# Latent attention's causal mask moved from TensorE products to a GpSimd select, new orders of work, and filler products in TensorE's idle spots

## What was changed

The latent scores no longer get mask products. After the exponentials of a masked group are written, GpSimd sets the entries above the diagonal to zero in place (`mk`), and the value product waits for that. The rotation of a quad on GpSimd becomes three tasks, so that others may go between. The plan's simulation lets VectorE tasks named in `PORT` and all GpSimd tasks take turns. Where the simulation has TensorE idle for over 0.9 us (0.6 us ahead of short tasks), it puts products into a free bank that nothing reads, one for each 0.24 us of the gap less 0.35 us. Five more of them stand between the two plans. Costs, priorities and weights of both plans are new, and so is the order of the tasks.

```diff
+IDLE, SHORT, FILL = 0.9, 0.6, 0.24
...
 # Plan: new values in COST, ORDER and WISH of both plans, among them
+    PORT = {"exl", "ewl", "scl", "gwl", "mup", "krot", "krl"}
...
-                need = [x]
+                cut = self.LATENT and masked(ph, g)
+                need = [add("POOL", "mk", ("mk", n, ph, g), x) if cut else x]
...
             if kind == "sc":
-                return ((0.66 if self.LATENT else 0.23)
-                        + 0.08 * len(steps) * masked(task[2], group_of_step(*task[2:4])))
+                return 0.66 if self.LATENT else 0.23 + 0.08 * len(steps) * masked(task[2], group_of_step(*task[2:4]))
...
+        if kind == "mk":
+            return 0.66 * len(group_pieces(*task[2:4]))
...
                 if e == "PE":
+                    if t - stopped > (IDLE if task[0] in self.MODE or task[0] in ("bld", "eu", "up", "ed", "turn") else SHORT):
+                        taken = {x for r in self.held for x in self.banks(r)}
+                        bank = min((x for x in range(8) if x not in taken), key=lambda x: (since.get(x, 0.0), x), default=None)
+                        if bank is not None:
+                            room_at = max(stopped, since.get(bank, 0.0))
+                            self.warm[task] = (bank, self.last_owner.get(bank), int((t - room_at - 0.35) / FILL))
...
+                if e == "POOL" or (e == "DVE" and task[0] in self.PORT):
+                    c += max(0.0, port - t)
+                    port = t + c
...
-            r = add("POOL", "rot", ("rot", n), r, old)
+            for j in range(3):
+                r = add("POOL", "rot", ("rot", n, j), r, old)
...
-            diag = masked(ph, group_of_step(ph, i))
+            diag = masked(ph, group_of_step(ph, i)) and not lat
...
-                pe.wait_ge(sig["exp"], c("exp", n, ph, min(2 * g + 1, LASTS[ph])))
+                if lat and masked(ph, g):
+                    pe.wait_ge(sig["mk"], c("mk", n, ph, g))
+                else:
+                    pe.wait_ge(sig["exp"], c("exp", n, ph, min(2 * g + 1, LASTS[ph])))
...
+            if task[0] == "mk":
+                n, ph, g = task[1:]
+                pool.wait_ge(sig["exp"], c("exp", n, ph, min(2 * g + 1, LASTS[ph])))
+                for _, off, _ in group_pieces(ph, g):
+                    square = PR[:, group(n, ph, g) % NPR, :, off:off + P]
+                    ins = pool.affine_select(out=square, in_=square, compare_op=ALU.is_ge, fill=0.0, base=0,
+                                             pattern=[[0, QUAD], [1, P]], channel_multiplier=-1)
+                ins.then_inc(sig["mk"], 1)
+                return
...
+        def pe_warm(pe, plan, c, task):
+
+            to, owner, n = plan.warm[task]
+            if n > 0 and owner is not None:
+                pe_room_free(pe, c, owner)
+            for _ in range(n):
+                pe.matmul(bank(to), idA[:, 0, :], pick[:, :], start=True, stop=True)
...
 # pe_first and pe_late, ahead of each task
+                if task in plan.warm:
+                    pe_warm(pe, plan, c, task)
...
 # pe_late, at its start
             pe.wait_ge(sig["cmc"], 2)
+            pe.wait_ge(sig["exp"], counter(False)("exp", NN - 1, *LAST_SC))
+            pe.wait_ge(sig["red"], counter(False)("red", NN - 1, 1, LASTU[1]))
+            for _ in range(5):
+                pe.matmul(bank(0), idA[:, 0, :], pick[:, :], start=True, stop=True)
```

More of the change, by code:

```diff
@@ L111 @@
     SINGLES = (4, 5, 6, 7)
-    COST = {"turn": 0.2, "proj": 1.9, "m4": 0.25, "ct": 0.27, "crow": 1.2, "den": 0.72, "ev": 0.58, "ln": 0.63,
+    COST = {"turn": 0.2, "proj": 1.9, "m4": 0.2, "ct": 0.27, "crow": 1.2, "den": 0.72, "ev": 0.58, "ln": 0.63,
             "rx": 0.63, "on": 1.27, "add": 0.68, "qk": 1.75, "qkh": 1.02, "qkl": 1.22, "val": 1.9, "vc": 1.02, "vs": 0.5,
-            "put": 7.0, "egb": 2.7, "exh": 0.6, "exl": 0.69, "ewh": 0.68, "ewl": 0.69, "eu": 1.28, "eg": 0.68, "eh": 0.75,
-            "et": 1.3, "ed": 0.87, "eup": 0.75, "mean": 0.87, "cen": 0.69, "sq": 0.63, "var": 0.87, "vln": 0.65, "vex": 0.63,
+            "put": 7.0, "egb": 2.7, "exh": 0.6, "exl": 0.69, "ewh": 0.62, "ewl": 0.66, "eu": 1.3, "eg": 0.61, "eh": 0.69,
+            "et": 1.3, "ed": 0.87, "eup": 0.69, "mean": 0.87, "cen": 0.69, "sq": 0.63, "var": 0.87, "vln": 0.65, "vex": 0.63,
             "scl": 0.75, "rlg": 4.6, "ro": 0.34, "rxp": 0.31, "rrk": 0.8, "rtp": 0.48, "gd": 0.4, "cmc": 0.6, "cmp": 2.0}
@@ L119 @@
     MODE = {"sc": 1, "un": 1, "pv": 2}
[L120 to L125, removed]
[3 rows of a table removed]
+    PORT = {"exl", "ewl", "scl", "gwl", "mup", "krot", "krl"}
+    ORDER = {"ACT": ("eg", "vc", "rxp", "exh", "ewh", "cmc", "ev", "qkh", "exp", "rx", "vln", "ln", "vex", "sq"),
+             "DVE": ("ro", "exl", "cen", "ewl", "qkl", "eup", "add", "m4", "ct", "red", "den", "scl", "eh"),
+             "POOL": ("et", "on", "vs"),
+             "SP": ("gd", "crow", "put", "egb")}
+    WISH = {"scm": 2, "unm": 2, "leadm": 6, "upm": 2, "bldm": 2, "sc": 2, "sc1": 1, "un0": 1.9, "un2": 2.85,
[3 rows of a table added]
     def __init__(self):
@@ L333, in simulate @@
         self.slot, self.owner_before = {}, {}
+        self.warm, since, stopped = {}, {}, 0.0
         self.held, self.last_owner = dict(self.at_first), {x: o for r, o in self.at_first.items() for x in self.banks(r)}
@@ L341, in simulate @@
         left = len(self.needs)
-        pending = []
+        pending, port = [], 0.0
         t = 0.0
@@ L347, in simulate @@
                     back[s] = max(seen[x] for x in self.frees[own])
+                    since.update((x, back[s]) for x in self.banks(s))
                     del self.held[s]
@@ L390, in simulate @@
                 free[e] = t + c
+                if e == "PE":
+                    stopped = t + c
                 seen[task] = t + c + self.LAND.get(task[0], 0.12 if e == "PE" else 0.03)
@@ L463 @@
     COST = dict(Plan.COST, **{
[L464 to L467, removed]
[4 rows of a table removed]
+        "ve0": 0.63, "scb": 0.49, "ff": 1.27, "xqh": 0.6, "xql": 1.3, "wqh": 1.2, "wql": 1.4, "key": 0.98, "km": 1.4,
+        "ksw": 1.4, "kh": 0.6, "kl": 0.69, "krot": 1.22, "krh": 1.02, "krl": 1.22, "kput": 2.4, "val": 1.85, "rlg": 3.65, "vc": 0.3,
+        "bld": 1.31, "bt": 1.22, "swp": 1.46, "rot": 2.36, "rotd": 1.22, "roth": 1.02, "rotl": 1.22, "lath": 1.02,
+        "latl": 1.22, "put": 4.8, "lg": 0.98, "rt": 0.19, "rex": 0.25, "gtr": 0.4, "gtc": 0.68, "gs": 0.5,
[4 rows of a table added]
         "fup": 0.7, "tr": 0.5, "wl1": 4.5, "wl2": 1.2, "cp": 0.69, "st": 0.6})
@@ L475 @@
              "vln": "exp", "vex": "exp", "ve0": "exp", "rex": "exp", "de": "exp", "dl": "exp", "dx": "exp"}
[L476 to L487, removed]
+    ORDER = {"ACT": ("ev", "eg", "sq", "roth", "krh", "vln", "ewh", "rxp", "sg", "kh", "vex", "si", "ge", "exh", "vc",
+                     "dx", "rex", "exp", "dl", "ve0", "lath", "th", "ab", "ln", "xp", "xh", "de", "xqh", "gwh", "wqh",
+                     "rx"),
+             "DVE": ("ro", "exl", "eh", "gtc", "scl", "den", "cen", "ct", "ewl", "scb", "hf", "krot", "m4", "rt", "eup",
+                     "cv", "dt0", "gt", "mup", "bd", "kl", "oup", "st3", "mya", "cp", "bt", "krl", "wql", "rotl", "dts",
+                     "latl", "fup", "ksw", "swp", "scn", "km", "st2", "add", "rotd", "red", "fya", "gwl"),
+             "POOL": ("mk", "pct", "on", "mk", "pbt", "rot", "ff", "xql", "et", "xl", "psg"),
+             "SP": ("wl2", "egb", "wl1", "crow", "put", "gd", "st", "kput")}
@@ L489, in build @@
+    WISH = {"scm": 3, "unm": 2, "leadm": 3, "upm": 3, "bldm": 3, "sc": 2.04, "sc1": 1.24, "un0": 1.98, "un2":
+            2.39, "lead": 4, "un1": 1.05, "une": 1.17, "pv3": 0.82, "ahead": 3, "pv": 2.84, "qk": -1.92, "vl":
+            8.18, "proj": 9.87, "ed": 1, "mean": -0.05, "eu": 1.13, "eu1": 0.05, "mode": 0.46, "bldf": -2.69,
+            "bld2": 3.15, "bld": 2.15, "up": -0.36, "dn": 2.88, "short": -0.61}
     def build(self):
@@ L517, in turned @@
     def turned(n):
-        return ("rotl", n) if n in FAST else ("rot", n)
+        return ("rotl", n) if n in FAST else ("rot", n, 2)
     def prologue(self, kk, b):
@@ L676, in cost @@
         if task[0] == "cv" and task[2]:
-            return 1.2
+            return 1.9
         return super().cost(task)
@@ L1765, in room_turned @@
             else:
-                eng.wait_ge(sig["rot"], 3 * c("rot", n))
+                eng.wait_ge(sig["rot"], c("rot", n, 2))
         def put_landed(eng, n):
@@ L2311, in pool_late @@
                 elif kind == "rot":
-                    n, = args
-                    pool.wait_ge(sig["swp"], c("swp", n))
-                    put_landed(pool, n - 1)
+                    n, j = args
                     b0 = BT[:, 0:2, :]
                     hi, lo = two(STG[:, 0, :]), two(STG[:, 1, :])
[L2317 to L2320, removed]
+                    if j == 0:
+                        pool.wait_ge(sig["swp"], c("swp", n))
```

(7 more changed lines are left out.)

## The computation

```python
x = x + 0.5 * _L0_ffn_ref(_layernorm(x), ...)      # experts, E = 8
x = x + _L0_attn_ref(_layernorm(x), ...)           # first attention
x = x + 0.5 * _L0_ffn_ref(_layernorm(x), ...)
x = x + 0.5 * _L1_ffn_ref(_layernorm(x), ...)      # latent attention + experts
x = x + _L1_attn_ref(_layernorm(x), ...)           # scan
x = x + 0.5 * _L1_ffn_ref(_layernorm(x), ...)      # latent attention + experts
return x

# inside _L1_ffn_ref, 16 heads, t = 1024
att = jnp.einsum('bhqd,bhkd->bhqk', q, k) / jnp.sqrt(jnp.float32(D))
mask = jnp.tril(jnp.ones((t, t), dtype=bool))
att = jnp.where(mask, att, jnp.float32(-jnp.inf))
att = jax.nn.softmax(att, axis=-1)
y = jnp.einsum('bhqk,bhkd->bhqd', att, v)
```

## The kernel as it stood

| what | value |
|---|---|
| median of 3 runs | 1414.62 us (1412.48 to 1416.68) |
| profiled execution | 1418.79 us, span 1417.0 us |
| TensorE busy | 1325.2 us (94%), 10934 products |
| VectorE busy | 1010.7 us (71%) |
| ScalarE busy | 876.9 us (62%) |
| GpSimd busy | 394.6 us (28%) |
| mean granted TensorE clock | 0.982 |
| mask products of the scores (L1290) | 1536, 1024 of them in the latent attention |
| chain that ended last | TensorE 75%, VectorE 11%, ScalarE 8%, issue 4% |

### One profiled run, no edit

The page is one execution under the profiler, slowest core; times in us unless marked ns, Lnnn a source line. Parts: engine busy times, 40 slices in busy tenths (PEclk is TensorE's granted clock), DMA queues, the critical chain, the costliest instruction groups (busy, mean ns, idle before and its releaser), DMA issues.

```text
span 1417.0 us, 27150 instructions
## 1 busy us (share of the span) xinstructions
PE 1325.2 (94%) x10934; PEld 565.5 (40%) x10934; DVE 1010.7 (71%) x1554; ACT 876.9 (62%) x1124; POOL 394.6 (28%) x317
## 2 busy tenths in 40 slices
PE   7999998989889999989999998989998999999997
PEld 6444333333334444343444343433432334433443
DVE  5444778899915447789887977688878697977635
ACT  5344347788774553366666867766777576675672
POOL 4554420101112555452220332021305033202010
PEclk9999999999999999999999999999998999999998
DMA  6633101000003631011111010010010101101100
GB/s 168 130 61 71 30 9 35 13 2 2 1 1 72 164 60 34 9 24 24 35 24 23 2 24 7 18 35 17 8 23 1 24 12 24 31 8 24 24 2 15
DMA packets 31876, 45.80 MB, mean 32 GB/s; under 512 B 5941, under 2 KB 12789, under 8 KB 31701
## 3 DMA queue, kind: packets, MB, share of 16 engines
q1 hardware_dynamic: 31752, 44.08, 14.7%
HBM read 25.39 MB, written 1.18 MB: 19 GB/s over the span
## 4 chain that ended last, share of the span: by engine, by line
PE 75%; DVE 11%; ACT 8%; issue 4%; DMA 1%; POOL 1%; SPq 0%; ACTq 0%; DVEq 0%; POOLq 0%
PE ps L1283 13%; PE ps L1383 12%; PE ps L1328 8%; ACT PR L1461 6%; PE ps L1249 6%; PE ps L1269 5%; PE ps L1250 5%; PE ps L1251 5%; DVE BM L1551 3%; PE ps L1880 2%; PE ps L1261 2%; PE ps L1347 2%; PE ps L1290 2%; PE ps L1394 2%; PE ps L1395 1%
## 5 line engine op out<-in xcount | busy, mean ns | idle before, releaser
L1461 ACT ACTIVATE PR<-ps 128x1024 f32<-128x1024 f32 x432 | 431.4, 1027 | 204.1 <-PE ps L1290 133.5
L1551 DVE TENSOR_REDUCE BM<-ps 128x2 f32<-128x1024 f32 (+2 forms) x384 | 350.6, 950 | 52.1 <-PE ps L1269 50.7
L1283 PE MATMUL ps<-QS,KS 48*128 48x512 f16 (+7 forms) x2688 | 306.6, 329 | 28.6 <-ACT PR L1461 21.8
L1383 PE MATMUL ps<-PR,VS 128*32 128x512 f32 (+3 forms) x2304 | 232.1, 499 | 2.2 <-ACT PR L1461 1.7
L1283 PEld LDWEIGHTS ps<-QS,KS 48*128 48x128 f16 (+1 forms) x2688 | 108.7, 95 | 199.1 <-ACT PR L1461 87.5
L1269 PE MATMUL ps<-KS,QS 48*128 48x128 f16 (+2 forms) x1728 | 162.6, 274 | 19.0 <-DVE BM L1551 10.9
L1544 DVE TENSOR_REDUCE BM<-ps 128x8 f32<-128x1024 f32 x96 | 116.8, 1220 | 38.7 <-PE ps L1269 37.9
L1269 PEld LDWEIGHTS ps<-KS,QS 48*128 48x128 f16 x1728 | 68.8, 95 | 136.4 <-issue 50.2
L1592 POOL TENSOR_TENSOR OS<-OS,RX 128x512 f32<-128x512 f32 x24 | 31.8, 1327 | 266.9 <-ACT RX L1477 266.9
L1592 POOL TENSOR_TENSOR ON<-OS,RX 128x512 f32<-128x512 f32 x24 | 32.5, 1354 | 260.2 <-ACT RX L1477 260.2
L1249 PE MATMUL ps<-YA,QS 128*128 128x512 f16 x256 | 99.6, 389 | 0.2
(11 more groups left out here) (300 smaller groups left out, 2062.0 us busy)
## 6 DMA issues: line engine op xcount, KB each, us to landing
PR<-gates SPq DMA_DIRECT2D x32, 512.0 KB, 13.2
QS<-KS SPq DMA_DIRECT2D x64, 128.0 KB
QS<-KS SPq DMA_DIRECT2D x64, 64.0 KB
WM<-W_in SPq DMA_DIRECT2D x1, 2048.0 KB, 11.7
QS<-HL SPq DMA_DIRECT2D x48, 32.0 KB
KS<-HL SPq DMA_DIRECT2D x48, 32.0 KB
QS<-CT SPq DMA_DIRECT2D x96, 2.0 KB
PR<-x SPq DMA_DIRECT2D x4, 256.0 KB, 4.2
```

What stands on the lines that cost most here:

```text
L1283: ins = pe.matmul(ps[pair][:, w, off:off + cols], KS[rows, ks, kt * P:(kt + 1) * P], QS[rows, qs, (ph + 1) * TT - cols:(ph + 1) * TT], sta ...
L1383: ins = pe.matmul(dst[32 * j:32 * j + 32, TT - cols:TT], v, PR[:, buf, j, off:off + cols], start=(g == 0), stop=(g == NGRP[ph] - 1))
L1461: act.activation(dst, src, ACT.Exp, scale=0.125 if lat else 1.0).then_inc(sig["exp"], 1)
L1551: ins = dve.tensor_reduce(BM[:, ph, p, :, qt - 4 * ph, part], bnk[:, :, off:off + nk * P], AX.X, ALU.max)
```

## On the chip

The edit saved 1.1% of the run time.

| | before | after |
|---|---|---|
| median | 1415.65 us (1412.48 to 1420.24) | 1402.68 us (1399.17 to 1406.29) |
| ratio | 1 | 0.9892, 95% interval 0.9865 to 0.9918 |
| profiled execution, span | 1418.79 us, 1417.0 us | 1405.52 us, 1403.7 us |
| TensorE busy, products | 1325.2 us, 10934 | 1321.2 us, 10009 |
| GpSimd busy | 394.6 us | 475.9 us |

Faster by 1.1%: 13 us by the medians, 15 us by the ratio. TensorE's busy time hardly fell, although 1024 mask products went: the 99 fillers (products that nothing reads) put 25.8 us back.

The account below looks back on a forecast made before the run. TensorE was taken to bound the kernel from 650 us on. Mask products -23 us, select waits +5, fillers -8 and +3, new orders 0: -23 us, rounded to -20, giving 1394 us, range 1374 to 1412.

Parts of the forecast that it names:

- The mask products' time: Latent attention scores: 256 groups of four mask products, each about 0.09 us of the stream, about 23 us off TensorE.
- The selects' cost: Between exponential and value product: 128 GpSimd selects of 0.65 us, about 85 us, mostly hidden; 5 us charged for waits.
- The fillers: Products nothing reads, aimed at TensorE's clock in late stretches: win 8 us, cost 3 us where real products become ready behind.
- The new orders at 0: New orders of both plans: new costs but no removed work, so given 0 us.
- one of the two that the forecast hoped to speed up: Two 50 us stretches with clock averaging 0.86: about 14 us at the lower level in each, 7 us of speed lost.
- The forecast's way to a slower kernel: Selects queue on GpSimd, delay value products; fillers misplaced: 1 us per phase on 32 phases, about 1425 us; slower 0.08.
- The rounding of the forecast from 23 to 20 us: Sum of -23 us rounded to -20 because ScalarE's and VectorE's chains (maxima of 1.2 us per unit) take back a part.

## Afterwards

### Why the prediction was right, and where its sum was off

The forecast was 1394 us, faster, with 1374 to 1412 us as the range; the kernel took 1402.7 us, inside the range and on the forecast side. The gain was forecast at 20 us and is 13 us by the medians, 15 us by the ratio of 0.9892. The forecast's sum was 23 us for the mask products, less 5 us for waits on selects, plus 5 us net for the fillers, and nothing for the new orders. With the changed kernel's lists kept, the runs give 22.5 us, less 8.9 us, plus 3.5 us, and 1.8 us lost by the rest: 15.3 us. The mechanism of the swap was right. That the orders came to nearly nothing in this sum is luck, as shown below. (Differences of two runs are uncertain by 4 to 5 us.)

**Main cause.** The kernel became faster because the causal mask of the latent attention left TensorE, the bounding engine, under lists of tasks that suit the swap. With the lists of the changed kernel kept and the mask products put back, the kernel took 1415.8 us, 0.9988 of the time before: without the swap, nothing is gained. With neither mask products nor selects it took 1394.8 us, 0.9829. So the mask products cost 22.5 us, the selects that replace them cost 8.9 us, and the difference of 13.6 us is nearly the whole gain. The rest, 1.7 us, is what these lists and fillers bring without the swap, which is within the uncertainty of the measurement.

**The mask products' time: right.** The forecast took 256 groups at 0.09 us from the spacing of products in the stream, 23 us, and not from their busy time (91 us for 1536 of them, most of it overlapped). 22.5 us were measured. So here the spacing to the start of the next instruction gave the price of the pipelined products within the uncertainty; their busy time would have given about 60 us (two thirds of the 91 us).

**The selects' cost: mechanism right, too small.** 5 us were charged for waits ahead of the value products; 8.9 us were measured. Their own duration was read right (657 ns each, 82.3 us in all, against 0.65 us and 85 us). This is the term of the sum that was off most, by 3.9 us, which is still less than the uncertainty. Waits for selects do stand in the trace: 0.9 us in all ahead of the value products and 6.7 us ahead of their weight loads, in 15 waits of at most 0.6 us. But that they make the cost is not shown. In the latent stretch TensorE's time without a product was 51.2 us with the selects and 51.0 us with neither mask; its busy time was 9.2 us longer with them, at a mean granted clock of 0.98 against 0.99. Whether the waits of the weight loads lie inside what the profile counts as busy, or the clock of that one execution made the difference, stays open.

**The fillers: mechanism shown at one place, small.** Net 5 us were forecast (8 won, 3 lost); without the 99 fillers the kernel took 1405.9 us instead of 1402.7 us, 3.5 us by the ratios, with overlapping intervals. Between the first attention and the second expert block 14 products filled a gap of 3.6 us; the first four projection products behind it then took about 1.0 us a pair instead of 2.0 us. The passage took 20.9 us without the fillers and 19.1 to 20.1 us in three kernels with them and the same lists. In the latent stretch 72 fillers occupy 19 us, and the mean granted clock there is 0.98 with them, 0.99 without and 0.98 before the change: no gain of clock is shown there. The stretch from 1050 to 1100 us, one of the two that the forecast hoped to speed up, went from 0.86 before the change to 0.97, but it was at 1.00 with the same lists and no fillers, so it did not take the fillers to raise it. These clocks are of one execution each.

**The new orders at 0: the step that failed.** The forecast treated the new costs, priorities and weights as neutral and let the swap bring its 23 - 5 us whatever the order. It does not. The swap alone under the plans of before made the kernel slower: 1427.9 us, ratio 1.008. The change with the priorities and weights of before took 0.9986. The new costs, priorities, weights and fillers, with the mask left on TensorE and the lists made for that, took 1428.2 us, 1.0055. Only swap and new orders together gave 0.9892. So the new orders and fillers cost 8 us when they are made for mask products, and bring 27 us with the swap (1.008 - 0.9892); no single number could stand for them.

In the kernel with the swap alone, TensorE's time without a product in the latent stretch rose from 56 to 78 us in an execution that was 8 us slower than the others of its kernel. No one wait makes this: from before to the swap alone those for exponentials grew from 11.9 to 18.5 us, those for the maxima's reductions did not grow (24.4 and 22.1 us), selects added 2.6 us, and further VectorE work most of the rest. A lower clock does not explain it either: three executions were granted 0.980, as before the change, and took 1426.7 to 1428.2 us all the same. The forecast's way to a slower kernel, 1425 us by selects that queue on GpSimd, had about the right time for that case. Waits for selects were seen there (2.6 us on the value products, 10.9 us on their weight loads), but they are a part only, and that the time fits is not a proof of that way.

**The useful time and the first attention.** From before to after, TensorE's busy time without the fillers fell by 27.4 us in the latent stretch, and 14.1 us came back as idle or filler time. With the lists kept, the swap took 18.2 us off its busy time and added 2.5 us without a product, so most of those 14.1 us belong to the new order and the fillers, not to the swap. In the two profiled executions the first attention, whose work is unchanged, ended 3.9 us later after the change, but this is no loss that can be put down to its new list: in three other kernels with that list its last value products start at 412.0, 413.1 and 414.0 us, against 411.4 us before, and 412.8 us with the old list in the kernel with the swap alone. By 588 us before and after are level again. The rounding of the forecast from 23 to 20 us was meant for what the other engines take back and was too small: the four terms together miss 8 us.

**What stays open.** The turns of GpSimd and VectorE in the plan were not tried by themselves: taking them out of the simulation makes different lists throughout, and a difference in time could not be put down to the turns. For the same reason the 13 us between the swap alone and the change with old priorities are not split between costs, turns and fillers. Nor is it shown how much of the 13 us that the new priorities and weights bring (0.9986 - 0.9892) is a better rule and how much is a list that happens to suit. Two kernels that do the same work, with the mask on TensorE, under the same priorities, differ by 9.5 us (ratios 0.9988 and 1.0055), since their lists were made with different costs for two kinds of task; so a list alone can be worth that much.

### What to carry to other kernels

Price a pipelined product that is to go by the distance between the starts of its neighbours, and then ask whether the order of work still fits: in a kernel whose engines run fixed lists, taking 23 us off the bounding engine made it 11 us slower until the lists were made again. When two parts of a change are suspected, time all four combinations; here each part alone was slower or equal and only the pair was faster. Before a rule of order gets the credit, time a second list for the same work: here two of them were 9.5 us apart. Before a clock gets the blame, look at the granted clock of the other executions: here only the profiled one was low. To separate work from order, keep the lists and leave out only the instructions: that gave the price of each of the two masks directly.

### What the runs showed of the hardware that was not expected

**The recorded clock can be wrong at the start.** In the first 50 us the kernel before has a granted clock of 1.00, the kernel after 0.76:

```profile
0.00:50.00 50.00, 41.64 (x198) 28.53 (x199) 31.20 (x90) 27.80 (x58) 15.73 (x50) 1.00 0.56 141
```

```profile
0.00:50.00 50.00, 42.42 (x198) 27.94 (x199) 32.14 (x90) 27.29 (x57) 15.87 (x50) 0.76 0.51 140
```

But the products of the kernel before in that stretch took as long as those of the kernel after, with starts 0.43 us apart instead of the 0.22 us of later ones. From 25 to 30 us the record says 1.00 before and 0.50 after, so both ran at the lower level there:

```profile
28.84 0.63 PE L1251 MATMUL ps<-YA,QS 128*128 128x512 f16 x1
29.26 0.63 PE L1249 MATMUL ps<-YA,QS 128*128 128x512 f16 x1
```

```profile
27.82 0.64 PE L1271 MATMUL ps<-YA,QS 128*128 128x512 f16 x1
28.25 0.63 PE L1269 MATMUL ps<-YA,QS 128*128 128x512 f16 x1
```

So the means over the whole span, 0.982 before and 0.978 after, cannot be compared: the 0.24 x 50 us that count against the second do not count against the first. Four of the eight kept traces have 1.00 in this stretch and four have 0.76. The Trainium skill, "TensorE: Matmul & The Clock Gate", section "Seeing it yourself", warns that the recorded clock events on trn2 were seen to be unreliable; these rows agree.

**A two-input operation of VectorE slowed down beside GpSimd.** In the kernel before, an add over 32 x 1024 values in the rotation of the keys took 1.21 us when GpSimd was idle, and 2.14 and 2.15 us the two times that GpSimd ran two-input operations of its own. One of each:

```profile
1150.15 2.28 POOL L2306 TENSOR_TENSOR KS<-XN,KS 128x512 f16<-128x512 f32 x2
1151.37 2.15 DVE L2119 TENSOR_TENSOR BT<-BT,HL 32x1024 f32<-32x1024 f32 x1
```

```profile
670.96 1.21 DVE L2119 TENSOR_TENSOR BT<-BT,HL 32x1024 f32<-32x1024 f32 x1
```

The Trainium skill, "GPSIMD Engine Reference", section "8. Key points", says that GpSimd shares its SBUF interfaces with VectorE and contends with VectorE's instructions that have two SBUF inputs; the rows agree. VectorE's two costliest groups of instructions in this kernel read PSUM instead, and no run shows what the contention is worth.
